# One first block instead of two, 8-bit work moved behind the first attention, a maximum for each head, and a last tile whose token shift and table load go another way

## The chip, the cores and the metric

The kernel runs on the 8 cores of one Trainium2 chip, one program for all of them. A core has TensorE (PE; its weight loads are shown apart as PEld), VectorE (DVE), ScalarE (ACT), GpSimd (POOL) and SyncE (SP, which here only issues transfers). Two cores share a batch entry: both compute all 1024 rows of the first attention, and each then carries five of the eight 128-row tiles through the rest. The metric is the device time of the slowest core, in microseconds. Before the change three runs gave 1049.04, 1049.9 and 1052.45 us, median 1049.9.

## The reference, cut to what matters

```python
x = L0_attn_x                                  # 4 x 1024 x 128
xn = layernorm(x)
x = x + L0_attn(xn) + L0_ffn(xn)               # 16 causal heads of 64; 8-bit linear layer
xn = layernorm(x)
x = x + L1_attn(xn) + L1_ffn(xn)

def L0_attn(x):                                # s = k q^T, causal, softmax over the last axis
    attn = softmax(where(causal, k @ q.T, -1e10) / 8)
    return sum over heads of (attn @ v) @ W_O[head]
def L0_ffn(x):
    return quantize_e4m3(x).astype(f16) @ quantize_e4m3(weight).astype(f16).T + bias
def L1_ffn(x):                                 # six layers
    for i in range(6):
        x = attn_layer(shift_tokens(x), ...) + x         # 16 heads, windows of 32
        x = ffn_layer(shift_tokens(x), ...) + x          # layernorm, a * gelu(gate), W2
    return x
def shift_tokens(t):                           # second half of the channels: one token later
    a, s = split(t, 2, -1)
    return concatenate([a, pad(s, one row ahead)[:-1]], -1)
```

`L1_attn` is a full attention of 16 heads of 8 channels. It is not touched.

## The kernel before, in words

The program is a row of blocks, each with one instruction stream for each engine; a barrier of all engines stands between two blocks.

1. `load_phase` (lines 70 to 135). SP issues all first loads on one queue: the 8-bit weights, the identity, `x` (512 KB, into `keep.xres`), the two bias rows spread over 128 partitions, the three weight matrices of the first attention (512 KB each), its mask, its output weights and a small table (`turn`). SP then waits for both biases. VectorE turns the 8-bit weights into `keep.w8` with 12 short operations. GpSimd clears two buffers.
2. `norm0_phase` (lines 145 to 298). Two groups of four 128-row tiles: statistics (VectorE), reciprocal root (GpSimd), normalisation (VectorE, line 199), transposes (TensorE, line 265), copy to `keep.xnT` (ScalarE, line 286); then the 8-bit layer on the same rows: two casts (VectorE), matmuls with `w8`, a cast (ScalarE), and `xres = y16 + xbias` (VectorE), where `xbias` is formed by GpSimd.
3. `causal_attention_phase` (lines 401 to 632). Eight pairs of heads. Every engine runs a list of pieces written out by hand (lines 301 to 353): a `HEAD` list for the first pair, a repeating list, a `TAIL` list. Piece names: `R`, `C`, `W` make queries, keys and values (TensorE), `S0` to `S7` the scores of eight row tiles (line 505, tile t has t+1 times 128 columns for each of two heads), `M` adds the mask to the diagonal and takes the row maximum of both heads in one reduction (VectorE, line 556), `E` takes the exponential of both heads (ScalarE, line 613), `N` and `A` divide by the row sum, `T` transposes (TensorE, line 516), `P` copies the transposes out, `V` multiplies with the values (line 528), `WO` with the output weights, `Y` adds to `xres`. The scores live in four banks of PSUM: tiles 4 to 7 each take all four, so `S5` waits for `E4`, `S6` for `E5`, `S7` for `E6`, and the next pair's `S0` for `E7`.
4. `norm1_phase`, `full_attention_phase`: the second norm and the full attention.
5. `local_phase` (lines 1416 to 1893). Six layers of five tiles make a stream of 30 steps, n = 0 to 29, again by lists. For a tile, `O` and `MID` end its local attention (`keep.y_mid`), `SD` has SP move the shifted half by two transfers within SBUF into `shifted`, `ST` takes the statistics of both halves, `RT` (GpSimd) the reciprocal root, `NO` normalises, `F` transposes, `FC` scales and copies, `HG` and `HA` are the matmuls with `W1` for the gate and for `a`, `G` the Gelu, `PR` the product, `E` the matmul with `W2`, `OUT` the sum. `G` on ScalarE waits for `HG`, loads the Gelu table, computes three pieces, and loads the table of the logarithm and exponential again:

```python
act.wait_ge(hg_mm, n + 1)
...
act.preload_act_table_set("gelu_and_others")
```

6. `output_phase` (lines 1896 to 1913): after another barrier one addition of 640 columns (line 1907) and one transfer of 320 KB.

## Time and profile before

| | |
|---|---|
| time, median of three runs | 1049.9 us |
| profiled execution, slowest core | 1051.32 us |
| its span, core 4 (first to last instruction) | 1049.5 us |
| spans of the eight cores | 1041.3 to 1049.5 us |
| busy on core 4: PE, DVE, ACT, POOL | 953.8, 819.6, 714.7, 435.0 us |
| weight loads of PE | 625.9 us |
| first block | 0 to 15.4 us |
| first norm with the 8-bit layer | 15.5 to 27.3 us |
| first attention | 28.1 to 323.1 us |
| second norm and full attention | 324 to 493 us |
| local phase | 493 to 1045.3 us |
| last addition and transfer | 1045.8 us to the end |

All rows are of core 4, the slowest. Times in a row are microseconds from the start of its span unless a unit stands there. "Idle before" is the time the engine stood still ahead of the row, with an arrow to what ended it. Busy times of TensorE are modelled, since matmuls overlap in the array: the distance between the starts of two groups is the safer figure.

### The profile page before, as it was taken

The page shows a single profiled execution, that of the slowest core. Times are in us where ns is not written, and L with a number is a line of the kernel's source. Part 1 is how long each engine was busy: PE and PEld are TensorE (multiplying, and loading weights), DVE is VectorE, ACT ScalarE, POOL GpSimd, SP SyncE. Part 2 cuts the span into 40 slices and gives each one's busy share as a digit, 9 for nine tenths or more (in the row PEclk, how much of TensorE's full clock was granted, in tenths as well). Part 3 has the DMA queues.
Part 4 walks back from the last instruction along what each step waited for, and adds up shares of the span by engine and source line. Part 5 has one row for each costly group of instructions (what it writes and reads, how often), then busy time and mean ns, then how long its engine had stood idle before and what let it go on. Part 6 is the DMA issues. An engine that isn't in the chain of part 4 may idle for free. (4 is left out here: it accounts for less than half of the span.)

```text
span 1049.5 us, 33769 instructions; the slowest of 8 cores (1041.3 to 1049.5 us)
## 1 busy us (share of the span) xinstructions
PE 953.8 (91%) x13315; PEld 625.9 (60%) x13315; DVE 819.6 (78%) x1606; ACT 714.7 (68%) x1390; POOL 435.0 (41%) x647
## 2 busy tenths in 40 slices
PE   1799999999985799998899999999999998999984
PEld 0456665666654234333467676777777676766773
DVE  4577787778775788880898989999999898989842
ACT  1576777677761278885567777777778686777763
POOL 2000000000002544303896767677777676666610
PEclk9899999999998599998899999999999999999996
DMA  4000000000000212200232334343433343413110
GB/s 111 1 1 1 2 1 2 1 2 1 2 1 11 68 56 74 73 4 1 52 97 62 98 87 109 86 120 88 109 85 105 85 107 85 107 49 84 45 46 14
DMA packets 47495, 55.86 MB, mean 53 GB/s; under 512 B 12654, under 2 KB 26732, under 8 KB 47340
## 3 DMA queue, kind: packets, MB, share of 16 engines
q1 hardware_dynamic: 47340, 53.71, 19.5%
q8 instruction: 107, 1.75, 0.7%
q14 instruction: 48, 0.39, 0.1%
HBM read 20.91 MB, written 0.33 MB: 20 GB/s over the span
## 5 line engine op out<-in xcount | busy, mean ns | idle before, releaser
L1552 POOL TENSOR_TENSOR lo_rot<-lo_by_cos,lo_by_sin 128x512 f32<-128x512 f32 x120 | 152.2, 1278 | 88.9 <-DVE lo_by_sin L1768 88.9
L758 POOL TENSOR_SCALAR n_var<-n_meanvar 128x4 f32<-128x4 f32 x2 | 0.8, 382 | 305.7 <-DVE n_meanvar L703 305.7
L1658 PE MATMUL lo_ps<-lo_wqk,lo_xT 128*128 128x512 f32 x240 | 119.5, 617 | 3.2 <-ACT lo_xT L1840 1.6
L1168 DVE TENSOR_REDUCE fa_row_max<-fa_ps 128x1 f32<-128x512 f32 x160 | 101.8, 685 | 23.9 <-PE fa_ps L1089 23.0
L613 ACT ACTIVATE ca_prob<-ca_ps,ca_neg_max 128x256 f32<-128x256 f32 (+7 forms) x128 | 93.9, 740 | 35.0 <-DVE ca_neg_max L556 35.0
L1575 POOL TENSOR_TENSOR lo_unit<-lo_rot,lo_rnorm 128x1024 f32<-128x1024 f32 x60 | 112.9, 1903 | 2.2 <-POOL lo_rnorm L1567 0.2
L1844 ACT ACTIVATE lo_square<-lo_ps 128x512 f32<-128x512 f32 x120 | 72.5, 606 | 43.2 <-PE lo_ps L1658 43.1
L1766 DVE TENSOR_TENSOR lo_by_cos<-lo_ps,lo_tables 128x512 f32<-128x512 f32 x120 | 81.7, 681 | 20.0 <-ACT lo_square L1844 20.0
L1203 ACT ACTIVATE fa_prob<-fa_ps 128x640 f32<-128x640 f32 x128 | 82.8, 704 | 14.3 <-PE fa_ps L1099 9.8
L516 PE MATMUL ca_ps<-ident,ca_prob 128*128 128x128 f32 x576 | 85.1, 282 | 5.7 <-issue 2.7
L516 PEld LDWEIGHTS ca_ps<-ident,ca_prob 128*128 128x128 f32 x576 | 63.2, 142 | 44.7 <-issue 31.6
L556 DVE TENSOR_REDUCE ca_neg_max<-ca_ps 128x2 f32<-128x256 f32 (+3 forms) x64 | 86.9, 1358 | 2.2
L505 PE MATMUL ca_ps<-ca_colT,ca_rowT 64*128 64x512 f32 (+3 forms) x384 | 78.3, 520 | 6.2 <-ACT ca_prob L613 6.1
L1668 PEld LDWEIGHTS lo_ps<-ident,lo_unit 128*128 128x128 f32 x480 | 57.1, 144 | 33.4 <-issue 25.9
L1772 DVE TENSOR_REDUCE lo_sumsq<-lo_square 128x8 f32<-128x512 f32 x120 | 73.5, 670 | 0.0
L528 PE MATMUL ca_ps<-ca_probT,ca_val 128*64 128x256 f32 (+1 forms) x640 | 69.3, 363 | 0.9 <-DVE ca_probT L563 0.9
L1668 PE MATMUL lo_ps<-ident,lo_unit 128*128 128x128 f32 x480 | 64.0, 278 | 3.2 <-POOL lo_unit L1575 3.1
L1875 ACT COPY lo_vrows<-lo_ps 128x512 f32<-128x512 f32 x60 | 34.8, 587 | 45.3 <-PE lo_ps L1663 43.5
L1658 PEld LDWEIGHTS lo_ps<-lo_wqk,lo_xT 128*128 128x128 f32 x240 | 41.7, 194 | 38.2 <-issue 32.4
L563 DVE COPY ca_probT<-ca_ps 128x512 f32<-128x512 f32 x80 | 50.6, 632 | 14.5 <-PE ca_ps L516 14.5
L1663 PE MATMUL lo_ps<-lo_wv,lo_xT 128*128 128x512 f32 x120 | 60.2, 600 | 0.0
L1089 PE MATMUL fa_ps<-fa_colT,fa_rows 64*128 64x512 bf16 x160 | 56.3, 429 | 3.5 <-ACT fa_colT L1213 1.8
(184 smaller groups left out, 2188.0 us busy)
## 6 DMA issues: line engine op xcount, KB each, us to landing
lo_vblocks<-lo_vrows SPq DMA_DIRECT2D x180, 128.0 KB
lo_vblocks<-lo_vrows SPq DMA_DIRECT2D x120, 64.0 KB
lo_wqk<-in_Wqk SPq DMA_DIRECT2D x48, 128.0 KB, 3.0
lo_wv<-in_Wv SPq DMA_DIRECT2D x24, 128.0 KB, 2.9
lo_wo<-in_Wo SPq DMA_DIRECT2D x24, 128.0 KB, 2.6
lo_w<-in_W SPq DMA_DIRECT2D x12, 170.5 KB
l_wqkv<-in_l_w SPq DMA_DIRECT2D x3, 512.0 KB, 10.0
ff_shifted<-y_mid SPq DMA_DIRECT2D x30, 31.8 KB
```

The costliest lines, as they stand in the source:

```text
L505: last = pe.matmul(sc[:, h, k:e], rowT[par][r, t * P:(t + 1) * P], colT[par][r, k:e], start=True, stop=True)
L516: last = pe.transpose(ps[:, T_BANK + g % 2, k * P:(k + 1) * P], prob[:, (TILES * n + t) % 3, h, j * P:(j + 1) * P], keep.ident[:])
L556: dve.tensor_reduce(neg_max[:, t, :], sc[:, :, 0:(t + 1) * P], AX.X, ALU.max, negate=True).then_inc(max_done, 1)
L613: last = act.activation(prob[:, (TILES * n + t) % 3, h, 0:(t + 1) * P], sc[:, h, 0:(t + 1) * P], ACT.Exp, bias=neg_max[:, t, h:h + 1], acc ...
L1168: dve.tensor_reduce(row_max[:, s, t, k, half:half + 1], shared(piece, n), AX.X, ALU.max).then_inc(reduced, 1)
L1203: act.activation(prob[:, j % 2, :, half * HALF_Q:(half + 1) * HALF_Q], ps[:, S_BANK + 2 * (u % 2):S_BANK + 2 * (u % 2) + 2, 0:HALF_Q], ACT ...
L1552: pool.tensor_tensor(rot[:, g].rearrange("p h d -> p (h d)"), by_cos[:, g], by_sin[:, g], ALU.add).then_inc(rot_done[g], 1)
L1575: pool.tensor_tensor(unit[:, a:b].rearrange("p c h d -> p (c h) d"), rot[:, a:b].rearrange("p c h d -> p (c h) d"), rnorm[:, s, 8 * a:8 * ...
L1658: pe.matmul(bank, tokens, wqk[ls][:, col:col + 512], start=True, stop=True).then_inc(qk_mm[c], 1)
L1668: last = pe.transpose(bank[:, j * P:(j + 1) * P], c[:, j * P:(j + 1) * P], keep.ident[:])
L1766: dve.tensor_tensor(oc, src, table(0, 0, LOC_HD), ALU.mult).then_inc(rot_parts[g], 1)
L1772: dve.tensor_reduce(sumsq[:, s, 8 * g:8 * g + 8], square[:, g].rearrange("p (h d) -> p h d", d=LOC_HD), AX.X, ALU.add).then_inc(sumsq_done ...
```

## The change

- `load_phase` goes away. Its loads move into `norm0_phase` and the first attention. `x` comes in two halves of four tiles, the first by SP's queue, the second by ScalarE's. SP then loads the identity, the columns of the first four head pairs of the three weight matrices (256 KB each), the raw 8-bit weights, the first bias and the mask. The other columns, the output weights, the second bias and `turn` are issued by SP inside the first attention.
- `norm0_phase` keeps statistics, root, normalisation, transposes and the copy to `xnT`. The identity's bf16 copy goes to ScalarE. GpSimd clears its buffers first and makes no `xbias` there.
- The 8-bit layer moves into `causal_attention_phase`: VectorE makes the four casts and the 12 weight operations ahead of its list, GpSimd makes `xbias` when both biases have come, and three pairs of pieces join the lists once: `L` (matmuls), `J` (ScalarE cast), `Q` (VectorE addition).
- `M` takes the maximum of each head by itself, and `E` waits for each head's own. All nine lists of the first attention and its bank table are new.
- Last step of the local phase, n = 29: `SD` is not issued. `F` first makes the shifted half by two matmuls with a shifted identity (`shift`, made at the start of the phase by GpSimd and ScalarE) into PSUM; then 20 matmuls on the bf16 identity whose result nobody reads (`keep_busy`), and 9 ahead of `E`.
- `G` loads the Gelu table ahead of its wait; the last step doesn't load the other table again.
- `output_phase` goes away: in the last layer `OUT` is followed by an addition of 128 columns, and SP sends each tile by itself.

```diff
-def load_phase(nc, keep, dram):
...
-                sp.wait_ge(biases, 32)
...
-def norm0_phase(nc, keep):
+def norm0_phase(nc, keep, dram):
...
+            @block.sync
+            def _(sp):
+                sp.dma_start(keep.xres[:, 0:NT, :], rows[:, 0:NT, :]).then_inc(x_loaded[0], 16)
+                sp.dma_start(keep.ident[:], dram["ident"]).then_inc(ident_loaded, 16)
+                for k in range(3):
+                    sp.dma_start(keep.l0_wqkv[:, k, first], dram["l0_w"][k][:, first]).then_inc(keep.l0_first, 16)
+                sp.dma_start(keep.w8_raw[:], dram["w8T"]).then_inc(keep.w8_loaded, 16)
+                sp.dma_start(keep.bias0[:], dram["bias0"].rearrange("(a c) -> a c", a=1).broadcast_to([P, P])).then_inc(keep.biases, 16)
+                sp.dma_start(keep.l0_mask[:], dram["mask0"]).then_inc(keep.mask_loaded, 16)
...
                 for g in range(NORM_STEPS):
-                    quantize(g)
-                    normalize(g + 2)
-                    widen(g)
-                    statistics(g + 3)
-                    if g > 0:
-                        result(g - 1)
-                result(NORM_STEPS - 1)
...
+                    statistics(g)
                 for g in range(NORM_STEPS):
+                    normalize(g)
...
+                act.dma_start(keep.xres[:, NT:2 * NT, :], rows[:, NT:2 * NT, :]).then_inc(x_loaded[1], 16)
+                act.wait_ge(ident_loaded, 16)
+                act.copy(keep.identb[:], keep.ident[:]).then_inc(keep.identb_done, 1)
...
+CA_ONCE = ("L0", "L1", "J0", "J1", "Q0", "Q1")
...
+            @block.gpsimd
+            def _(pool):
+                pool.wait_ge(keep.biases, 32)
+                for g in range(2):
+                    pool.tensor_tensor(xbias[:, g], keep.xres[:, g * NT:(g + 1) * NT, :],
...
-                pe.wait_ge(keep.l0_loaded, 16 * L0_LOADS)
+                pe.wait_ge(keep.l0_first, 48)
...
+                    elif piece[0] == "L":
+                        g = int(piece[1])
+                        pe.wait_ge(w8_done, 1)
+                        pe.wait_ge(x8b_done, g + 1)
+                        for j in range(NT):
+                            last = pe.matmul(bank[:, j * P:(j + 1) * P], x8b[:, g, j * P:(j + 1) * P], w8[:], start=True, stop=True)
+                        last.then_inc(l_mm[g], 1)
...
+                for g in range(2):
+                    dve.tensor_copy(x8[:, g], keep.xnT[:, g * NT * P:(g + 1) * NT * P], saturate=False).then_inc(x8_done, 1)
+                for g in range(2):
+                    dve.wait_ge(x8_done, g + 1)
+                    dve.tensor_copy(x8b[:, g], x8[:, g]).then_inc(x8b_done, 1)
+                dve.wait_ge(keep.w8_loaded, 16)
+                dve.tensor_scalar(small[:], keep.w8_raw[:], 128.0, -128.0, ALU.min, ALU.max).then_inc(w8_step, 1)
...
+                dve.wait_ge(keep.mask_loaded, 16)
...
-                        dve.tensor_reduce(neg_max[:, t, :], sc[:, :, 0:(t + 1) * P], AX.X, ALU.max, negate=True).then_inc(max_done, 1)
+                        for h in range(2):
+                            dve.tensor_reduce(neg_max[:, t, h:h + 1], sc[:, h, 0:(t + 1) * P], AX.X, ALU.max, negate=True).then_inc(max_done[h], 1)
...
-                        act.wait_ge(max_done, TILES * n + t + 1)
                         g = CA_CHUNKS[(t - 3) % TILES][-1]
                         at_least(act, t_filled[g % 2], chunk_count(n if t >= 3 else n - 1, g) + 1)
                         for h in range(2):
+                            act.wait_ge(max_done[h], TILES * n + t + 1)
...
+LO_KEEP = {("F", 29): 20, ("E", 29): 9}
+LAST = STREAM - 1
...
                     elif piece == "SD":
+                        if n == LAST:
+                            return
...
+                for t in range(QT):
+                    sp.wait_ge(summed, t + 1)
+                    sp.dma_start(rows[:, t], keep.xq[:, t]).then_inc(stored, 16)
...
+                pool.memset(shift[:], 0.0).then_inc(shift_made, 1)
...
+                    if piece == "F" and n == LAST:
+                        pe.wait_ge(mid_done, n + 1)
+                        pe.wait_ge(shift_made, 2)
+                        pe.matmul(turned, shift[:, 0:P], keep.y_mid[:, 1 + t, HALF:], start=True, stop=False)
+                        pe.matmul(turned, shift[:, P:2 * P], keep.y_mid[:, t, HALF:], start=False, stop=True).then_inc(turned_done, 1)
+                    if (piece, n) in LO_KEEP:
+                        keep_busy(pe, keep, ps[:, LO_BANK["T0"], HALF:], LO_KEEP[piece, n])
...
+                        if l == DEPTH - 1:
+                            dve.wait_ge(out_done, n + 1)
+                            dve.tensor_tensor(keep.xq[:, t], keep.xq[:, t], keep.y_in[:, 1 + t], ALU.add).then_inc(summed, 1)
...
+                act.wait_ge(shift_made, 1)
+                act.copy(shift[:, 1:1 + P], keep.ident[:]).then_inc(shift_made, 1)
                 act.preload_act_table_set("natural_log_exp_and_others")
...
+                        act.preload_act_table_set("gelu_and_others")
                         act.wait_ge(hg_mm, n + 1)
                         at_least(act, prod_done, 3 * n)
-                        act.preload_act_table_set("gelu_and_others")
...
-def output_phase(nc, keep, out):
```

For the first pair the new lists give this order. TensorE: R0 C0 S0 S1 R1 C1 S2 S3 T0 T1 L1 L0 S4 T2 W0 and on (before: R0 C0 C1 S0 S1 R1 S2 S3 T0 S4). ScalarE: after E3 come J1, J0, then A2. VectorE: M0 M1 N0 N1 M2 M3 N2 N3, and Q1, Q0 ahead of N4. In the repeating part the pieces are the same as before, in a somewhat shifted order.

## Rows read from the trace of the kernel before

**Rows 1.** Windows, core 4, loads (PE, PEld, DVE, ACT, POOL busy, clock, DMA share, GB/s).

```profile
2.00:3.00 1.00, 0.00 (x0) 0.00 (x0) 0.00 (x0) 0.00 (x0) 0.53 (x2) 1.00 0.50 133
...
4.00:5.00 1.00, 0.00 (x0) 0.00 (x0) 0.90 (x5) 0.00 (x0) 0.00 (x0) 1.00 0.82 232
```

**Rows 2.** DMA issues from 0 to 16 us: size, us to landing.

```profile
xres<-in_x SPq DMA_DIRECT2D x1, 512.0 KB, 9.0
```

**Rows 3.** Timeline, 0 to 36 us: start, duration, engine, line, operation, idle before.

```profile
3.33 0.22 DVE L118 TENSOR_SCALAR w_small<-w_raw 128x128 f32<-128x128 f32 x1
...
11.23 3.77 SPq L102 DMA_DIRECT2D turn<-in_turn  x1
...
15.49 0.87 DVE L187 BATCH_NORM_STATS2 n_stats<-xres 128x6 f32<-128x128 f32 x4 [9.57 <-PEq L89]
...
19.59 3.01 DVE L199 TENSOR_SCALAR n_xn<-xres,n_meanvar,n_rstd 128x128 f32<-128x128 f32 x4 [0.22 <-POOL n_rstd L244]
...
23.82 0.59 ACT L286 COPY xnT<-n_ps 128x512 f32<-128x512 f32 x1 [2.65 <-PE n_ps L265]
...
28.16 5.13 PE L487 MATMUL ca_ps<-xnT,l_wqkv 128*128 128x512 f32 x6 [2.17 <-PEq L296]
```

**Rows 4.** Normalisation by instruction, first norm: count, ns min/median/max, starts.

```profile
L199 DVE TENSOR_SCALAR n_xn<-xres,n_meanvar,n_rstd x8: 335/340/1303, 18.3 to 22.3; 128x128 f32<-128x128 f32 x8
```

**Rows 5.** Windows, causal stage, same columns as rows 1.

```profile
115.00:150.00 35.00, 34.43 (x242) 21.89 (x242) 27.29 (x47) 25.93 (x59) 0.00 (x0) 1.00 0.01 1
```

**Rows 6.** Timeline, TensorE, 115 to 153 us, pair 2 and start of pair 3.

```profile
115.75 1.95 PE L490 MATMUL ca_ps<-l_wqkv,xnT 128*128 128x128 f32 x16
...
129.78 0.60 PE L516 MATMUL ca_ps<-ident,ca_prob 128*128 128x128 f32 x4
130.21 1.02 PE L487 MATMUL ca_ps<-xnT,l_wqkv 128*128 128x512 f32 x2
131.07 0.60 PE L516 MATMUL ca_ps<-ident,ca_prob 128*128 128x128 f32 x4
...
145.13 3.46 PE L528 MATMUL ca_ps<-ca_probT,ca_val 128*64 128x256 f32 x32
...
150.74 1.95 PE L490 MATMUL ca_ps<-l_wqkv,xnT 128*128 128x128 f32 x16
```

**Rows 7.** Timeline, causal stage: maxima, exponentials and the next scores.

```profile
38.47 1.22 DVE L556 TENSOR_REDUCE ca_neg_max<-ca_ps 128x2 f32<-128x1024 f32 x1
...
204.07 2.29 DVE L556 TENSOR_REDUCE ca_neg_max<-ca_ps 128x2 f32<-128x2048 f32 x1
...
206.40 1.12 ACT L613 ACTIVATE ca_prob<-ca_ps,ca_neg_max 128x1024 f32<-128x1024 f32 x1 [1.63 <-DVE ca_neg_max L556]
...
208.75 0.93 PE L505 MATMUL ca_ps<-ca_colT,ca_rowT 64*128 64x128 f32 x8
```

**Rows 8.** Timeline, start of the local phase, ScalarE.

```profile
493.23 1.28 ACT L1831 ACT_TABLE_LOAD   x1 [2.93 <-PEq L979]
...
494.52 0.26 ACT L1839 COPY lo_xT<-lo_ps 64x128 f32<-64x128 f32 x1
```

**Rows 9.** Timeline, last tile, 1030 to 1050 us.

```profile
1031.06 0.83 PE L1740 MATMUL lo_ps<-lo_w,ff_prodT 128*128 128x128 f32 x6
...
1031.93 0.29 DVE L1824 TENSOR_TENSOR y_in<-lo_ps,ff_yb 128x128 f32<-128x128 f32 x1 [0.38 <-PE lo_ps L1740]
...
1035.45 0.23 DVE L1805 BATCH_NORM_STATS2 ff_stats<-y_mid 128x6 f32<-128x64 f32 x1 [3.23 <-DMA ff_shifted<-y_mid]
...
1037.79 0.45 PE L1728 MATMUL lo_ps<-ident,ff_xn 128*128 128x128 f32 x1 [5.89 <-DVE ff_xn L1813]
...
1040.52 1.28 ACT L1888 ACT_TABLE_LOAD   x1 [1.79 <-PE lo_ps L1735]
...
1043.33 1.62 PE L1740 MATMUL lo_ps<-lo_w,ff_prodT 128*128 128x128 f32 x6 [1.55 <-DVE ff_prodT L1819]
...
1046.69 0.40 SPq L1912 DMA_DIRECT2D out<-xq  x1
```

More of the change, by code:

```diff
@@ L30 @@
 L0_MASK = -1e10
-L0_LOADS = 5
+FIRST_PAIRS = 4
 DEPTH = 6
@@ L264, in flip @@
                     for j in range(NT):
[L265 removed]
+                        last = pe.transpose(ps[:, g, j * P:(j + 1) * P], xn[:, g, j, :], keep.ident[:])
                     last.then_inc(transposed, 1)
[L268 to L277 removed]
@@ L295, in norm0_phase @@
+                act.wait_ge(ident_loaded, 16)
+                act.copy(keep.identb[:], keep.ident[:]).then_inc(keep.identb_done, 1)
+                act.wait_ge(keep.identb_done, 1)
+                for g in range(NORM_STEPS):
+                    act.wait_ge(transposed, g + 1)
+                    act.copy(keep.xnT[:, g * NT * P:(g + 1) * NT * P], ps[:, g, :]).then_inc(xnT_done, 1)
     nc.clear_and_free_semaphores(taken)
@@ L382, in ca_sequence @@
             for piece, off in order:
-                if c + off == done[piece] and c + off < PAIRS:
+                if c + off == done[piece] and c + off < (1 if piece in CA_ONCE else PAIRS):
                     done[piece] += 1
@@ L485, in do @@
                         heads = slice(n * P, (n + 1) * P)
+                        if n == FIRST_PAIRS:
+                            pe.wait_ge(keep.l0_rest, 48)
                         if piece[0] in "RC":
@@ L1262, in build @@
             full_attention_phase(nc, keep)
-        local_phase(nc, keep)
-        output_phase(nc, keep, out)
+        local_phase(nc, keep, out)
 CHUNKS = ("Q0", "K0", "Q1", "K1")
@@ L1413, in make_table, with local_phase @@
                            ALU.mult).then_inc(self.tables_done, 1)
-def local_phase(nc, keep):
+def local_phase(nc, keep, out):
     with ExitStack() as ctx:
```

296 lines of the change are left out of this document (111 added, 185 removed), and 61 rows, old and new, of tables (CA_SCALAR, CA_SCALAR_HEAD, CA_SCALAR_TAIL, CA_TENSOR).

## The prediction

> **What bounds the kernel now.** I read the windows of the span first, then the timelines of its stages. They show three limits. At the start nothing computes until 15.49 us: the first statistics wait for a barrier, not for their rows [rows 3]. `x`, issued at 1.64 us, landed 9.0 us later, at 10.6 [rows 2], but SP had a last issue in hand until 11.23 + 3.77 = 15.00 [rows 3]; all engines waited for it. In the first attention TensorE is busy 34.43 of 35 us [rows 5]. At the end TensorE stands idle before nearly every step, and the last tile is a chain through all engines [rows 9].
>
> The first attention looks full on TensorE, but the timeline says something else. A pair lasts 150.74 - 115.75 = 34.99 us, from one group of value matmuls to the next pair's [rows 6]. For scores of tile 7 the maximum starts at 204.07 and takes 2.29, the exponential starts at 206.40 as soon as it has ended, its two heads take to 208.70, and the next pair's scores start at 208.75 [rows 7]. So scores, maximum, exponential and next scores are a closed ring with no slack at this link, and the links from tile 5 and 6 look alike; the lists fill TensorE's waits with transposes and value products. TensorE's own need is less than the period: by the starts of neighbouring groups a transpose takes (130.21 - 129.78)/4 = 0.108 us and a query or key group 0.86, a value matmul at most 3.46/32 = 0.108 [rows 6]. A pair has 72, 4 and 80 of them: 7.8 + 3.4 + 8.6 us. The scores (9.3), values (1.8) and output products (1.8), read in the same way over the 30 groups of that stretch, bring it to 32.7 us. Both limits, ring and engine, are near each other.
>
> **The start.** `x` and the identity are 0.59 MB. At the 133 to 232 GB/s of [rows 1], and from about 2 us on, they are in at 4.5 to 6.4 us, if the two halves share the engines and land together. I take 6, near the slower row, since all eight cores load at once; the far end is the 10.6 of before. From the statistics to the end of the copy of `xnT` it took 23.82 + 0.59 - 15.49 = 8.92 us [rows 3]. In there the second group's four normalisations took 3.01 us beside GpSimd's `xbias` [rows 3]; at the median of 340 ns four take 1.36 [rows 4], and `xbias` is no longer there: 7.3 us. The casts, matmuls and additions of the 8-bit layer that came after that copy are gone from here. A barrier costs about 15.49 - 15.00 = 0.5 [rows 3]. The attention then starts at 6 + 7.3 + 0.5 = 13.8 instead of 28.16: **-14.4 us** (-15.9 with `x` at 4.5, -9.8 at 10.6). Its weights, 0.77 MB behind `x`, are in at 8 to 12 us by the same rates, ahead of it.
>
> The Trainium skill ("Trainium Kernel Development and Optimization", Key Constraints) says that transfers issued by several engines run on the same 16 DMA engines and interleave, so that a second queue only saves time of issue. By that rule the two queues give 0.4 us and no bandwidth. No run so far has two queues; the sum above counts shared engines.
>
> **The moved 8-bit work.** VectorE has four casts and 12 weight operations ahead of its first mask. The 12 are as many operations of 0.22 us and a wait each as began at 3.33 [rows 3], 2.6 us; with the casts some 4.3. Its cover is TensorE's first six matmuls of 5.13 us [rows 3], of which the new order needs about the first four before the first scores, and ScalarE's copies. It just fits: zero, at most 1 if it doesn't. `L`, `J` and `Q` are 1.2 us on each of three engines, once, where the first pair is a ring with TensorE waiting: zero to 1.2. GpSimd's `xbias` now lies beside the first or second pair, and could stretch VectorE as it did in [rows 3]: zero to 1.6. Should the second bias come late, only `Q` waits, far behind.
>
> **A maximum for each head.** A reduction of 1024 columns takes 1.22 us [rows 7], of 2048 2.29: 0.15 fixed and 1.045 for 1024. With its own semaphore the first head's exponential of tile 7 can start 2.29 - 1.22 = 1.07 us earlier, and the second maximum (1.22) is ready when the first exponential (1.12) and its sum are out, so the ring is 1.07 shorter there. For tiles 4, 5, 6 the same line gives 0.67, 0.80, 0.94, and tile 3 adds 0.53: 4.0 us a pair. VectorE pays 8 x 0.15 = 1.2 a pair, on 27.3 of 35 busy [rows 5]. The ring alone would then need 31.0 us, but TensorE 32.7: from here TensorE is last. The bounds are 0 (the wait moves into TensorE's queue at once) and 34.99 - 32.7 = 2.3 us a pair. In fixed queues some waits always stay; I take two thirds, 1.5, and seven periods between eight pairs: **-10.5 us** (0 to -16). Behind the last value products of pair 7 no other pair fills TensorE, so the ring counts in full for tiles 5, 6 and 7: 0.80 + 0.94 + 1.07 = 2.8, and I leave 0.3 for the moved work: **-2.5 us** (-4 to +1.5).
>
> **The local phase.** Its start gets later: ScalarE's first table load takes 1.28 and its first copy follows 0.01 us behind [rows 8]; now a clearing by GpSimd and a 128-column copy stand ahead of that load, about 0.35 each: **+0.7 us**. In the middle, ScalarE comes to `G` with the gate long done, so loading first changes nothing there; the sums of single tiles are two VectorE operations of 0.29 in five steps, hidden except in the last two.
>
> **The last tile** [rows 9]. `ST` starts at 1035.45, after the two transfers. With matmuls of 64 columns instead (two short ones behind the product that runs 1031.06 + 0.83), VectorE is next: its `OUT` ends at 1031.93 + 0.29 = 1032.22, the added sum takes it to 1032.6. That is -2.85. `F` to the Gelu: 1037.79 to 1041.80, 4.0 us, with the load waiting for the matmuls at 1040.52. Now the load follows `FC`, which ends 0.95 after `F` starts; the Gelu comes 0.95 + 1.28 = 2.2 after `F`, and the gate's matmuls are ready by then: -1.8. The last product took 1.62 where the tile before took 0.83, the durations of 1.2 and 2.4 GHz; the idle-time matmuls should keep the upper level: -0.8. From its end (1044.95) to the transfer at 1046.69 lay 1.74 us with a barrier and an addition of 640 columns; now two additions of 0.29 and a wait: -1.0. Together **-6.4 us**. The 20 extra matmuls are some 2.2 us at 2.4 GHz (20 x 0.108, an estimate from [rows 6]) in a gap of 2.3; if the clock falls anyway, they take 4.3, `F` waits for them, 9 more hold up `E`, and only -2 stays.
>
> A table load, then, costs its 1.28 us here, with no gap before the next instruction [rows 8]. The Trainium skill ("ScalarE: Activation LUTs", What ACT_TABLE_LOAD costs) adds a drain of about 1380 ns to every switch. By that rule the early load would save 1.4 us more at the last tile; the row shows none, so the sum leaves it out.
>
> **The sum.** Against the profiled execution's 1051.3 us (1049.5 span and 1.8 around it): -14.4 - 10.5 - 2.5 + 0.7 - 6.4 = -33.1, 1018.2. That execution is 1.4 above the median of the runs, 1049.9, so I expect 1016.8: **1017 us**.
>
> **Rivals.**
> - TensorE is the bound already, as its 34.43 of 35 says, and the period stays at 35. Then the 10.5 are missing: 1027. For it: hardly any wait of TensorE shows in the stage. Against: 32.7 by starts, and the ring in [rows 7].
> - The rows of `x` still land at 10.6, because the loads behind them share their engines: 1021 with the rest as forecast, 1032 with both.
> - TensorE bounds nothing, and the ring alone sets the period, 31.0: 7 x 4.0 = 28 instead of 10.5, 999 us. The weight loads, 21.89 of 35 [rows 5], are what speaks for it, the 32.7 against. The Trainium skill ("Perfetto Trace Analysis", Identifying the Most-Contended Engine) would judge by those 63% rather than by matmul time.
> - Slower than before: the new order of the first attention leaves TensorE long enough idle that its granted clock falls to 1.2 GHz inside the stage. Each pair at that level costs up to 32.7 us more, and one whole pair eats all the gain: 1050, two 1082. For it: the last tile shows such a fall after idle time. Against: 1.00 through the whole window [rows 5], with 0.57 us idle in 35.
>
> **How the numbers follow.** The forecast (period 32.7 to 34.3, early start) has 0.66, for 1007 to 1023. The full TensorE or a late `x`, or both, 0.25, for 1021 to 1033. The ring alone 0.05; slower than before 0.04. Taking all terms at their best ends gives 1007, at their worst about 1041. The range 1006 to 1032 leaves out the two last cases and the worst corner. A time within 0.3% of 1049.9, about what a measurement can't tell from no change, would need nearly all of the loss case's price and no more: 0.01. Faster 0.95, slower 0.04.
>
> **What would show it.** The first scores' matmul at 12 to 16 us; the period between value groups (35 before) at 33 to 34, with the exponential starting about half a reduction after the mask; a first copy of the local phase 2 us after its barrier instead of 1.3; `ST` of the last tile within 1.5 us of `MID`, the Gelu 2.2 after `F`, the last product under 1 us. A period of 35 or a start after 18 us would prove the sum wrong.

## The result, and the profile of the changed kernel

| | before | after |
|---|---|---|
| time, median of four | 1049.5 us | 1018.8 us |
| profiled execution | 1051.32 us | 1018.27 us |
| its span, slowest core | 1049.5 us (core 4) | 1016.5 us (core 2) |
| spans of the eight cores | 1041.3 to 1049.5 | 1007.2 to 1016.5 |

The ratio is 0.9695, with a 95% interval of 0.9678 to 0.9713. The forecast was 1017 us, with 1006 to 1032. Ratios and stages are read from executions whose cores kept one level of granted clock: one of the four of the changed kernel took 1130.8 us, with 0.82 to 0.83 granted on half of the cores, and is not in the ratio, and of the last run below only stretches outside such a fall (0.81 for 159 us on four cores) are read.

Where the time went in the profiled execution, stage by stage in microseconds, as the median of the eight cores and on the core that ended last (`W2` is the second matrix of the feed-forward layer, its product the piece `E`):

| stage | before, median | after, median | difference | slowest to slowest |
|---|---|---|---|---|
| until the first matmul of the first attention | 28.2 | 12.8 | -15.4 | -16.2 |
| first attention | 294.95 | 280.66 | -14.3 | -14.0 |
| second norm, full attention | 169.9 | 169.9 | 0 | +0.1 |
| local phase until the `W2` product of step 28 | 535.9 | 535.4 | -0.5 | +2.9 |
| from there to the last sum | 15.62 | 8.95 | -6.7 | -6.7 |
| last sum to the end of the span | 2.82 | 1.98 | -0.8 | +0.9 |
| sum | | | | -33.0 |

So the sum of the forecast, -33.1, was met on the slowest core, but not term by term: the start, the first attention and the last tile gave 3.0 us more than forecast, and the slowest core lost 3.2 us in places that had no term in the sum (2.2 of them in the local phase behind its start). In the mean of the eight cores the local phase lost only 0.6, which is its start.

The start. This is the timeline of the changed kernel, core 2, 0 to 14 us (start, duration, engine, line, operation, idle before):

```profile
0.72 0.48 ACTq L155 DMA_DIRECT2D xres<-in_x  x1
0.73 0.45 SPq L101 DMA_DIRECT2D xres<-in_x  x1
...
4.12 0.87 DVE L128 BATCH_NORM_STATS2 n_stats<-xres 128x6 f32<-128x128 f32 x4 [4.12 <-DMA xres<-in_x]
...
8.30 1.11 DVE L136 TENSOR_SCALAR n_xn<-xres,n_meanvar,n_rstd 128x128 f32<-128x128 f32 x4 [0.22 <-POOL n_rstd L119]
...
10.62 0.58 ACT L161 COPY xnT<-n_ps 128x512 f32<-128x512 f32 x1 [0.62 <-PE n_ps L150]
...
11.99 2.90 PE L391 MATMUL ca_ps<-xnT,l_wqkv 128*128 128x512 f32 x3 [1.40 <-PEq L163]
```

The statistics now wait for their rows (the releaser is the DMA, no longer a sequencer as in [rows 3]). The normalisation of four tiles takes 1.11 us, not 3.01. From the end of the copy, 11.20, to the first matmul it is 0.79 us. Four cores start at 12.0 us, four at 13.5 to 14.3. No run takes the start apart piece by piece; its parts are read from this timeline.

The first attention. The period from one pair's first scores to the next is 33.35 us on every core for five of the seven distances, before 34.98; the first is 33.2 instead of 34.7 in the median, the last 33.71 instead of 34.40. These are the two rows of TensorE's timeline that show it, core 2, and between them the links of the ring at tile 7:

```profile
145.88 0.43 DVE L490 TENSOR_TENSOR ca_ps<-ca_ps,l_mask 128x256 f32<-128x256 f32 x1 [0.84 <-PE ca_ps L416]
146.35 2.36 DVE L493 TENSOR_REDUCE ca_neg_max<-ca_ps 128x1 f32<-128x1024 f32 x2
147.67 1.11 ACT L561 ACTIVATE ca_prob<-ca_ps,ca_neg_max 128x1024 f32<-128x1024 f32 x1 [0.62 <-DVE ca_neg_max L493]
...
148.77 1.11 ACT L561 ACTIVATE ca_prob<-ca_ps,ca_neg_max 128x1024 f32<-128x1024 f32 x1
...
150.12 0.93 PE L416 MATMUL ca_ps<-ca_colT,ca_rowT 64*128 64x128 f32 x8
...
183.47 0.93 PE L416 MATMUL ca_ps<-ca_colT,ca_rowT 64*128 64x128 f32 x8
```

The first exponential starts 1.32 us after the maxima begin, where it took 2.33 [rows 7]; the second starts without a wait. In the windows view TensorE has no idle time left, where it had 0.57 us in 35 [rows 5]:

```profile
128.00:161.35 33.35, 33.35 (x242) 22.05 (x240) 27.71 (x54) 25.84 (x59) 0.00 (x0) 1.00 0.01 1
```

The start of the local phase, timeline of ScalarE and GpSimd, core 2. The clearing and the copy of the shift matrix stand ahead of the table load, and the first copy comes 1.92 us after TensorE's first matmul of the phase instead of 1.26:

```profile
463.14 0.31 POOL L1507 MEMSET ff_shift<- 128x256 f32 x1 [12.39 <-POOLq L927]
...
463.49 0.30 ACT L1808 COPY ff_shift<-ident 128x128 f32<-128x128 f32 x1 [3.27 <-POOL ff_shift L1507]
463.81 1.28 ACT L1809 ACT_TABLE_LOAD   x1
465.10 0.26 ACT L1817 COPY lo_xT<-lo_ps 64x128 f32<-64x128 f32 x1
```

The last tile, timeline of core 2:

```profile
1003.85 0.83 PE L1710 MATMUL lo_ps<-lo_w,ff_prodT 128*128 128x128 f32 x6
1004.05 0.29 DVE L1772 TENSOR_TENSOR y_mid<-lo_ps,y_in 128x128 f32<-128x128 f32 x1 [1.61 <-PE lo_ps L1694]
...
1004.91 2.35 PE L47 MATMUL lo_ps<-identb 128*128 128x256 bf16 x20
...
1005.25 0.22 DVE L1774 BATCH_NORM_STATS2 ff_stats<-y_mid 128x6 f32<-128x64 f32 x1
1005.39 0.21 DVE L1779 BATCH_NORM_STATS2 ff_stats<-lo_ps 128x6 f32<-128x64 f32 x1
...
1007.61 0.30 PE L1698 MATMUL lo_ps<-ident,ff_xn 128*128 128x128 f32 x1 [0.36 <-DVE ff_xn L1786]
...
1008.43 1.28 ACT L1864 ACT_TABLE_LOAD   x1
...
1009.73 0.87 ACT L1868 ACTIVATE ff_gelu<-lo_ps,lo_b 128x128 f32<-128x128 f32 x3
...
1011.23 0.91 PE L1710 MATMUL lo_ps<-lo_w,ff_prodT 128*128 128x128 f32 x6
...
1012.50 0.29 DVE L1800 TENSOR_TENSOR xq<-xq,y_in 128x128 f32<-128x128 f32 x1
```

From the end of `MID` (`y_mid`) to the statistics it is 0.91 us (3.9 before), from `F` to the Gelu 2.12 (4.03), the last product takes 0.91 (1.62), and from its end to the transfer's issue it is about 0.7 (1.74) [rows 9].

### The profile page after: what moved, and what is told of

Same layout as the page of the kernel before. It is cut to its first block, busy times and chain, and to the rows that moved or that the text cites. A ratio compares the mean times of both kernels' runs of the same rounds, so it can differ in the third digit from the quotient of the medians.

```text
span 1016.5 us, 33897 instructions; the slowest of 8 cores (1007.2 to 1016.5 us)
## 1 busy us (share of the span) xinstructions
PE 949.3 (93%) x13348; PEld 629.8 (62%) x13348; DVE 821.8 (81%) x1673; ACT 712.5 (70%) x1391; POOL 434.5 (43%) x648
## 4 chain that ended last, share of the span: by engine, by line
PE 42%; DVE 5%; issue 3%; ACT 2%; POOL 1%; DMA 0%; POOLq 0%; DVEq 0%; SPq 0%; ACTq 0%
PE lo_ps L1628 9%; PE lo_ps L1633 5%; PE lo_ps L1694 5%; PE lo_ps L1638 4%; PE lo_ps L1679 4%; PE lo_ps L1659 4%; PE lo_ps L1705 4%; PE lo_ps L1686 3%; PE lo_ps L1666 2%; PE lo_ps L1710 2%; DVE lo_sumsq L1742 1%; PE lo_ps L1647 1%; DVE lo_by_cos L1736 1%; DVE lo_by_sin L1738 1%; PE lo_ps L1698 1%
## 5 line engine op out<-in xcount | busy, mean ns | idle before, releaser
L1151 ACT ACTIVATE fa_prob<-fa_ps 128x640 f32<-128x640 f32 x128 | 82.8, 704 | 14.3 <-PE fa_ps L1047 9.8
L493 DVE TENSOR_REDUCE ca_neg_max<-ca_ps 128x1 f32<-128x256 f32 (+7 forms) x128 | 91.0, 753 | 2.2
L416 PE MATMUL ca_ps<-ca_colT,ca_rowT 64*128 64x512 f32 (+3 forms) x384 | 75.2, 510 | 4.0 <-ACT ca_prob L561 3.2
L1694 PE MATMUL lo_ps<-lo_wo,lo_zT 128*128 128x128 f32 x480 | 59.8, 279 | 0.0
```

The costliest lines, as they stand in the source:

```text
L493: dve.tensor_reduce(neg_max[:, t, h:h + 1], sc[:, h, 0:(t + 1) * P], AX.X, ALU.max, negate=True).then_inc(max_done[h], 1)
L1694: last = pe.matmul(bank[:, 0:P], zT[:, j // QUAD, (j % QUAD) * P:(j % QUAD + 1) * P], wo[ls][:, j, :], start=(j == 0), stop=(j == PAIRS - 1))
```

## The experiments

Unless another reference is named, the reference is the changed kernel, and stage times are medians of the eight cores. Lines of the diffs that only follow from those shown are left out (`...`).

**Is it the split maxima?** One maximum for both heads again, all else as changed:

```diff
-                        for h in range(2):
-                            dve.tensor_reduce(neg_max[:, t, h:h + 1], sc[:, h, 0:(t + 1) * P], ...).then_inc(max_done[h], 1)
+                        dve.tensor_reduce(neg_max[:, t, :], sc[:, :, 0:(t + 1) * P], ...).then_inc(max_done[0], 1)
```

> The changed kernel with one maximum for both heads again; the new order of the first attention stays. Theory A (the split opens the ring): the first exponential of a tile again waits for the reduction of both heads, the exponential of tile 7 starts some 1 us later against its mask, and the period between the groups of value matmuls goes from 33.35 back to about 35.0 us; 7 x 1.65 and some 2 in the last pair, so 1031 to 1033 us against 1018.8. Theory B (the new order did it, or TensorE alone bounds): the period stays within 0.3 of 33.35, VectorE is even 1.2 us a pair less busy, and the time is 1017 to 1020.

Measured: period 35.30 us, first attention 299.6 instead of 280.7, ratio to the kernel before 0.9885 (0.9862 to 0.9907), 1038 us. TensorE's groups of scores now show what releases them (lines view, TensorE, 120 to 190 us: busy time, mean ns, idle before):

```profile
L416 PE MATMUL ca_ps<-ca_colT,ca_rowT 64*128 64x512 f32 (+3 forms) x96 | 18.7, 509 | 3.3 <-ACT ca_prob L560 3.3
```

Theory A holds. The stage lost 19 us, some 5 more than expected: the new order, without the split, is slower than the old order was (35.30 against 34.98).

**Is it the split alone?** The kernel before with the two reductions and two semaphores, the old order:

```diff
-                        dve.tensor_reduce(neg_max[:, t, :], sc[:, :, 0:(t + 1) * P], AX.X, ALU.max, negate=True).then_inc(max_done, 1)
+                        for h in range(2):
+                            dve.tensor_reduce(neg_max[:, t, h:h + 1], sc[:, h, 0:(t + 1) * P], AX.X, ALU.max, negate=True).then_inc(max_done[h], 1)
```

> The kernel before with a maximum for each head and nothing else changed; its order of the first attention stays. Theory A: the period goes from 34.99 to about 33.4 us, seven periods and the last pair give 11 to 14, so 1036 to 1040 us against 1049.5. Theory B (the gain lies in the new order): the period stays at 34.5 to 35, and the time at 1046 to 1050. Theory C (both are needed, since pieces queued behind the wait stand where the old order wants them): 34 to 34.5, 1041 to 1046.

Measured: period 34.78, ratio 0.9985 (0.9973 to 0.9997), 1048 us; the whole stage takes 291.6 us instead of 294.95, as the first period is shorter too. That is theory B's number. Yet the wait that the split was made for is almost gone. The waits view, 120 to 190 us (engine, what waited, releaser: us in total, times, longest), has first for the kernel before and then for this one:

```profile
ACT ca_prob L613 <- DVE ca_neg_max L556: 9.7, 10, 1.6
...
PEld ca_ps L505 <- ACT ca_prob L613: 2.3, 6, 0.8
```

```profile
ACT ca_prob L615 <- DVE ca_neg_max L558: 3.2, 6, 0.7
```

Scores no longer wait for an exponential, and the period falls by 0.2. By the starts of neighbouring matmuls TensorE loses 0.70 us behind the output products, 0.43 among the transposes, 0.2 at the scores and 0.07 behind the value groups, compared with the changed kernel: 1.4 us a pair, all of the difference of 34.78 to 33.35. So it is both parts together that bring the 1.63, which is the reason that theory C gave. For these places the profile names no releaser. For the largest the timeline shows what was late (core 0): `T` waits for `N` and `A` of its tile, and the transposes behind the output products start 0.1 us after the end of `A`, ScalarE's division of the 768 columns that they read. In the kernel before it is the same, 0.70 us too.

```profile
161.54 0.94 ACT L607 ACTIVATE ca_prob<-ca_prob,ca_rden 128x768 f32<-128x768 f32 x1
162.58 0.63 PE L517 MATMUL ca_ps<-ident,ca_prob 128*128 128x128 f32 x4 [0.45 <-issue]
```

The old order thus puts these transposes behind a piece that isn't ready for them; for the other places that is argued, not shown.

**What bounds the period now?** First less work for TensorE, then a shorter ring:

```diff
-                            for j in range(4):
+                            for j in range(4 if n == 0 else 1):
...
-                        for k in range(4):
+                        for k in range(4 if n == 0 else 1):
```

> The changed kernel, where pairs 1 to 7 leave out three of four matmuls of every value group and of every output product, so that TensorE has 3/4 x (1.78 + 1.78) = 2.7 us less to do in a pair and every other engine the same. Theory A (TensorE itself bounds the period now): 33.35 falls to 30.7, or to the 31 where the ring closes. Theory B (the ring through maximum and exponential still bounds): the period stays within 0.3 of 33.35, and TensorE shows the 2.7 us as idle time.

```diff
-... sc[:, h, 0:(t + 1) * P], AX.X, ...
+... sc[:, h, 0:(t + 1) * P // (2 if t >= 4 else 1)], AX.X, ...
```

> The changed kernel with the maxima of tiles 4 to 7 over the first half of their columns, so each head's reduction falls from 0.78 to 1.18 us to some 0.45 to 0.65: the ring gets 1.7 us shorter in a pair, VectorE has 3.4 less. Theory A (TensorE bounds): the period stays within 0.3 of 33.35. Theory B (the ring bounds): it falls by 1.5 or more, to below 31.9, and the whole by 10 us or more.

Measured: with shorter maxima the period stays at 33.35, though the exponential's wait for them falls from 3.2 to 0.8 us in 70 (1019.1 us). With less for TensorE it falls to 32.20, by 1.15 of the 2.7 taken away (1012.1 us). Windows view, 120 to 190 us, first with shorter maxima, then with less for TensorE:

```profile
120.00:190.00 70.00, 70.00 (x503) 46.53 (x504) 51.30 (x116) 54.74 (x128) 0.00 (x0) 1.00 0.01 1
```

```profile
120.00:190.00 70.00, 68.53 (x471) 42.11 (x471) 59.99 (x121) 56.47 (x132) 0.00 (x0) 1.00 0.00 1
```

TensorE bounds the period of 33.35, and what lies behind it closes at 32.2: there TensorE waits again, and the lines view names the copies of the transposes on VectorE, not the maxima:

```profile
L427 PE MATMUL ca_ps<-ident,ca_prob 128*128 128x128 f32 x159 | 23.6, 278 | 1.4 <-DVE ca_probT L500 0.9
```

**What does the moved 8-bit work cost?** Its pieces, casts, weight operations and bias sums taken out:

```diff
-                if c + off == done[piece] and c + off < (1 if piece in CA_ONCE else PAIRS):
+                if c + off == done[piece] and c + off < (0 if piece in CA_ONCE else PAIRS):
...
-                    dve.tensor_copy(x8[:, g], ...)
...
-                    pool.tensor_tensor(xbias[:, g], ...)
```

> The changed kernel without the 8-bit layer: the casts and weight operations ahead of VectorE's list, the matmuls, casts and additions L, J, Q and GpSimd's bias sums are left out, the rest stays in place. Reference of the changed kernel: the first attention lasts 279.9 to 281.8 us on the eight cores, median 280.7. Theory A (the moved work lies beside waits of the first pair, as forecast): the stage gets 0 to 1 us shorter, 279.7 to 280.7. Theory B (the second addition of 1.28 us holds up N5, the bias sums stretch VectorE to 1.39 where 0.35 is usual, and the first pair is a ring): 2 to 4 us shorter, 276.7 to 278.7.

Measured: first attention 280.71 us against 280.66 (277.6 to 281.5 on the cores against 279.9 to 281.8). The moved work is free within that spread, though the trace of the changed kernel shows the bias sums of GpSimd (20.12 to 22.66 us) beside a normalisation that takes 1.39 us on VectorE where 0.35 is usual, and ScalarE idle 2.84 us behind the second addition.

**Does the second queue bring anything?**

```diff
                 sp.dma_start(keep.xres[:, 0:NT, :], rows[:, 0:NT, :]).then_inc(x_loaded[0], 16)
+                sp.dma_start(keep.xres[:, NT:2 * NT, :], rows[:, NT:2 * NT, :]).then_inc(x_loaded[1], 16)
...
-                act.dma_start(keep.xres[:, NT:2 * NT, :], rows[:, NT:2 * NT, :]).then_inc(x_loaded[1], 16)
```

> The changed kernel with both halves of x on SP's queue, the second right behind the first and ahead of the identity. Reference: the first matmul of the first attention starts at 12.0 us on four cores and at 13.5 to 14.3 on four. Theory A (the queues share the same engines, so a second queue saves only the issue): 0.4 to 0.8 us later, 12.4 to 15.1. Theory B (a second queue brings bandwidth of its own): the second half lands 1.5 us or more later, 13.5 to 16.

Measured: the first attention starts at 12.55 us against 12.78, from 11.5 to 12.8 on the cores against 12.0 to 14.3. Not even the issue is lost. The timeline of core 0:

```profile
0.73 0.44 SPq L101 DMA_DIRECT2D xres<-in_x  x1
1.23 0.50 SPq L102 DMA_DIRECT2D xres<-in_x  x1
...
3.61 0.87 DVE L129 BATCH_NORM_STATS2 n_stats<-xres 128x6 f32<-128x128 f32 x4 [3.61 <-DMA xres<-in_x]
...
5.97 0.87 DVE L129 BATCH_NORM_STATS2 n_stats<-xres 128x6 f32<-128x128 f32 x4 [1.07 <-DMA xres<-in_x]
```

On one queue the first half is there at 3.6 and the second at 6.0; on two they landed 0.4 us apart, at 4.1 and 4.5 on core 2 and at 6.3 and 6.7 on core 0. The first half earlier and the second later is as good here, as VectorE has work in between.

**The last tile, piece by piece.** Reference 8.95 us from the product of step 28 to the last sum.

```diff
-                        if n == LAST:
-                            return
...
-                        pe.matmul(turned, shift[:, 0:P], keep.y_mid[:, 1 + t, HALF:], start=True, stop=False)
-                        pe.matmul(turned, shift[:, P:2 * P], keep.y_mid[:, t, HALF:], start=False, stop=True).then_inc(turned_done, 1)
```

> The changed kernel with the two transfers for the shifted half of the last tile again in place of the two matmuls; keep-busy matmuls and early table load stay. Reference: from the start of the last-but-one W2 product to the end of the last sum 8.9 us on all eight cores (14.2 and an addition of 1.4 with its barrier before). Theory A (the forecast's term of 2.85): 11.7 to 12.1. Theory B (the transfers also leave TensorE idle so long that the clock falls): 13 to 14.5, with a last product of 1.6 us. Theory C (the transfers are hidden anyway): 8.9.

Measured: 13.6 us, 4.7 more. Theory B's time, but the last product is 0.83, not 1.6. Timeline of core 0:

```profile
1005.08 0.29 DVE L1764 TENSOR_TENSOR y_mid<-lo_ps,y_in 128x128 f32<-128x128 f32 x1 [1.13 <-PE lo_ps L1686]
...
1009.27 0.23 DVE L1768 BATCH_NORM_STATS2 ff_stats<-ff_shifted 128x6 f32<-128x64 f32 x1 [2.76 <-DMA ff_shifted<-y_mid]
...
1012.56 2.90 PE L1697 MATMUL lo_ps<-ff_xnT,lo_w 128*128 128x128 f32 x12 [0.64 <-ACT ff_xnT L1851]
...
1014.22 0.87 ACT L1857 ACTIVATE ff_gelu<-lo_ps,lo_b 128x128 f32<-128x128 f32 x3 [0.50 <-PE lo_ps L1697]
1015.25 2.02 PE L47 MATMUL lo_ps<-identb 128*128 128x256 bf16 x9
...
1017.11 0.83 PE L1702 MATMUL lo_ps<-lo_w,ff_prodT 128*128 128x128 f32 x6
```

The statistics of the second half come 2.85 us later after `MID` than in the changed kernel (3.90 to 1.05), as much as the forecast's term. The other 1.9 are the clock, which the windows of core 0 give as 0.50 (1.2 GHz) from 1011 to 1017 us, after TensorE had stood idle for two transfers: the gate matmuls take 2.90 instead of 1.56, and the nine keep-busy matmuls, 2.02 instead of 1.15, hold up the product behind them.

```diff
-LO_KEEP = {("F", 29): 20, ("E", 29): 9}
+LO_KEEP = {}
```

> The changed kernel without the 29 keep-busy matmuls at the last tile. Same reference, 8.9 us on all cores, last product 0.91 us. Theory A (they keep the clock, as forecast): the clock falls in the gap, the last product takes 1.6 us and the gate matmuls twice as long: 9.6 to 11. Theory B (the gap is too short for a fall, and F only waits behind them): 8.4 to 8.9, product still 0.9.

Measured: 10.3 us, 1.35 more; the last product takes 1.62 on six cores and 0.91 on two, the gate matmuls 2.1 to 2.9. Theory A. The timeline of core 2:

```profile
1006.45 2.90 PE L1705 MATMUL lo_ps<-ff_xnT,lo_w 128*128 128x128 f32 x12 [0.64 <-ACT ff_xnT L1862]
...
1010.40 1.62 PE L1710 MATMUL lo_ps<-lo_w,ff_prodT 128*128 128x128 f32 x6 [1.05 <-DVE ff_prodT L1792]
```

```diff
-                        act.preload_act_table_set("gelu_and_others")
                         act.wait_ge(hg_mm, n + 1)
                         at_least(act, prod_done, 3 * n)
+                        act.preload_act_table_set("gelu_and_others")
```

> The changed kernel with the Gelu table loaded behind the wait for the gate again. Reference: last tile 8.95 us from the product of tile 28 to the last sum, Gelu 2.11 us after F. Theory A (the load is simply moved from behind to beside the gate matmuls): Gelu 2.9 to 3.3 us after F, last tile 9.8 to 10.2, nothing else. Theory B (every switch of table adds a drain of some 1.4 us beyond the 1.28 of the load): the last tile 11 us or more.

Measured: 10.0 us, 1.05 more, the Gelu 3.16 after `F`. Theory A. In the timeline of core 0 the load begins when the gate is done, and the Gelu follows 0.02 us behind it:

```profile
1007.69 0.30 PE L1698 MATMUL lo_ps<-ident,ff_xn 128*128 128x128 f32 x1 [0.35 <-DVE ff_xn L1786]
...
1009.55 1.28 ACT L1866 ACT_TABLE_LOAD   x1 [1.07 <-PE lo_ps L1705]
...
1010.85 0.87 ACT L1868 ACTIVATE ff_gelu<-lo_ps,lo_b 128x128 f32<-128x128 f32 x3
```

**A better end?** What the slowest core lost in the local phase behind its start lies in steps 27 and 28: from product to product they took 14.35 and 13.40 us, on the slowest core of before 12.64 and 12.06. There the granted clock falls on core 2 and not on core 0, which needed 36.4 us from the product of step 25 to that of step 28 where core 2 needed 41.2 (windows of core 2; the clock is the figure behind the POOL column):

```profile
980.00:990.00 10.00, 7.54 (x41) 6.92 (x41) 3.15 (x11) 6.13 (x10) 0.77 (x2) 0.66 0.01 2
990.00:996.00 6.00, 3.19 (x144) 2.82 (x142) 3.34 (x10) 0.97 (x2) 0.87 (x3) 1.00 0.07 19
996.00:1003.00 7.00, 6.30 (x30) 6.17 (x31) 1.91 (x7) 4.88 (x8) 0.37 (x1) 0.51 0.07 19
```

Two runs side by side, the changed kernel as it is and one with the same cure for more steps:

> The changed kernel unaltered, as the yardstick for the two runs beside it: 1017 to 1021 us; the stages as before, with a first attention of 280 to 282 us, first copy of the local phase 1.92 us after its first instruction, last tile 8.95 us.

```diff
-LO_KEEP = {("F", 29): 20, ("E", 29): 9}
+LO_KEEP = {("F", 29): 20, ("E", 29): 9, ("TZ1", 28): 6, ("Z0", 29): 6, ("TZ1", 29): 10}
+TURNED = STREAM - 2
...
-                    if piece == "F" and n == LAST:
+                    if (piece, n) in (("F", LAST), ("T1", LAST)):
+                        u = LAST if piece == "F" else TURNED
...
+                    if (piece, n) == ("T0", LAST):
+                        keep_busy(pe, keep, bank, 16)
...
-                act.copy(shift[:, 1:1 + P], keep.ident[:]).then_inc(shift_made, 1)
...
+                        if n == QT:
+                            act.wait_ge(shift_made, 1)
+                            act.copy(shift[:, 1:1 + P], keep.ident[:]).then_inc(shift_made, 1)
```

> The changed kernel with three edits of the local phase: the last tile but one takes its shifted half by two matmuls too, 38 more keep-busy matmuls stand in TensorE's gaps of steps 28 and 29, and ScalarE copies the shift matrix after the first Gelu of layer 1 instead of ahead of its first table load. Theory A (the clock dips of the last 30 us cost time, and VectorE's statistics of tile 28, which wait 1.9 us for their transfers, hold up the normalisation of tile 29): no dip between 975 and 1005, products E27 to E28 in 9.5 to 11 us where the changed kernel has 10.9 without and 12 to 13.4 with a dip, first copy 0.6 earlier; 3 to 5 us together on the slowest core, 1013 to 1016 us. Theory B (TensorE's extra matmuls hold up what is queued behind them, and the dips are hidden behind VectorE and ScalarE): 1017 to 1021.

Measured: the changed kernel again 1018.3 us, ratio 0.9699 (0.9672 to 0.9726); the other, called two_tiles below, 1015.0, ratio 0.9675 (0.9652 to 0.9698). The intervals overlap, so 3 us are likely and not shown by the times. The stages agree with it: the first copy of the local phase comes 0.66 us earlier, and the product of step 28 follows that of step 27 in 10.6 us on all cores, where the changed kernel beside it needed 10.9 to 13.4. From step 26 to 27 it is 11.5 to 15.8, no better than 10.9 to 14.4. There something else is at work. TensorE's timeline, core 2 of the changed kernel, in the value product of step 28, which comes just ahead of the product of step 27:

```profile
978.35 1.44 PE L1679 MATMUL lo_ps<-lo_vblocks,lo_probT 64*32 64x64 f32 x125 [0.88 <-ACT lo_probT L1847]
981.80 0.30 PE L1679 MATMUL lo_ps<-lo_vblocks,lo_probT 64*32 64x64 f32 x3 [2.01 <-issue]
```

TensorE stops in the middle of a group, 3 matmuls before its end, and nothing releases it that the profile shows. On seven of eight cores it stops at this very matmul, for 1.4 to 2.3 us, and in other steps at other fixed ones (2, 13, 17, 21), at the same matmul on each core that stops there. On all seven a 16 KB packet of the queue "q8 instruction", of which the span has 108, began 0.3 to 0.9 us before TensorE fell idle. The kernel before has such stops too, in value products of steps 2 to 20. So I took two_tiles, without its 16 keep-busy matmuls ahead of `T0` of step 29, and shifted TensorE's instructions by 128 short ones (64 weight loads, 64 matmuls) in a place where it stands idle:

```diff
+                for k in range(64):
+                    pe.matmul(ps[:, V_BANK, 0:64], keep.identb[:], keep.identb[:, 0:64], start=True, stop=True)
                 flip(0)
                 flip(1)
```

> The kernel two_tiles without the 16 keep-busy matmuls ahead of T0 of step 29, and with 64 short matmuls that nobody reads (128 instructions for TensorE) in its first wait of the second norm, where it stands idle 8 us. In the changed kernel and in two_tiles, TensorE stops for 1.6 to 2.7 us inside the value product of tile 28, on most cores and always behind 125 of its 128 matmuls, while a 16 KB packet of instructions is on its way. Theory A (the place hangs on where TensorE's instruction stream is fetched next): the stop moves to 61 matmuls or out of that group, and other groups have theirs at other places; where it goes, E27 follows E26 by some 11 us instead of 13, and the time is 1012 to 1016 us. Theory B (that product waits there for data or for a neighbour): the stop stays behind 125, with 1.6 us or more, and the time is 1015 to 1018.

Measured: all stops have moved. On all eight cores there is none in step 28, and one in the value product of step 29, behind 116 of 128, for 2.0 to 2.3 us. Core 4:

```profile
979.28 1.47 PE L1681 MATMUL lo_ps<-lo_vblocks,lo_probT 64*32 64x64 f32 x128 [0.88 <-ACT lo_probT L1847]
...
990.98 1.37 PE L1681 MATMUL lo_ps<-lo_vblocks,lo_probT 64*32 64x64 f32 x116 [0.22 <-ACT lo_probT L1847]
994.33 0.33 PE L1681 MATMUL lo_ps<-lo_vblocks,lo_probT 64*32 64x64 f32 x12 [1.98 <-issue]
```

Theory A: the stop belongs to a place in TensorE's stream of instructions, not to that product's data. Where it left, step 27 took 11.3 us on four of the cores; where it came, step 28 took 12.9 to 14.2 instead of 10.6, to which the missing keep-busy matmuls may add. So nothing was won: 1020 us.

A run made for another question shows the same more cleanly. Without the 8-bit work TensorE has 8 matmuls less ahead of the local phase, and its stops come 9 matmuls later: behind 120 and 127 of steps 13 and 17, where the changed kernel has 111 and 118. The stop of step 28 thereby falls out of the value product on every core, and step 27 takes 10.9 to 11.0 us on all eight, where the changed kernel needs 10.9 to 14.4. So the stop, with what follows it, costs step 27 up to 3.5 us. Of the versions whose result is complete two_tiles is the fastest.

## Why the prediction came out right, and where it did not

- **Start, -14.4: right in kind, 1 to 2 us too small.** Measured -15.4 in the median, -16.2 on the slowest core. The mis-sized term is the landing of `x`, put at 6 us near the slower row of [rows 1]: on four cores the statistics began at 4.1 to 4.2 us, on the other four at 5.6 to 6.4. That the core that ended last was one of the early four is chance. From there to the end of the copy it was 7.08 where 7.3 was forecast, and the barrier 0.79 for 0.5. The rule of the Trainium skill ("Trainium Kernel Development and Optimization", Key Constraints) that a second queue saves only time of issue agrees with the run with one queue; here even that 0.4 us was worth nothing.
- **Moved 8-bit work, zero: right**, by the run without it (0.05 us). The signs that it might cost, a stretched normalisation and late additions, were real and off the path.
- **Period, -1.5 a pair: measured -1.63, with the steps behind it mis-sized.** I put TensorE's need at 32.7, and took two thirds of the 2.3 between 32.7 and 34.99 because some waits always stay. In fact no wait stayed, and the need is 33.35: the 72 transposes of a pair take 8.8 us, not 7.8, mostly since TensorE loses 0.09 us behind each group of them that scores or value products follow, and the queries and keys 3.65, not 3.4; scores and value products were 0.5 less than summed. The need 0.65 too low and 0.8 of waits that did not stay nearly cancel, so the close hit of this term is luck. The ring was put at 31.0; the limit behind TensorE closes at 32.2, through the copies of the transposes. (The price of a reduction is written there as 1.045 us for 1024 columns; the rows give 1.07, and the terms use that.) That TensorE is the bound, which I gave as the reason, is shown by the pair of runs with less for TensorE and less for the ring. The rival that TensorE was full before fell on the period of 33.35, the one by which the ring alone decides on the unchanged 33.35 with half the maxima. The seven distances together gave -10.25 in the mean of the cores, for -10.5: the first gave 1.4, the last 0.7.
- **What I had not weighed: the order.** The prediction gave the whole gain to the split maxima. Alone they gave 0.2 of 1.63 us a pair, and the new order alone lost 0.3. The sentence "the wait moves into TensorE's queue at once", which I had as the lower bound of zero, is nearly what happens in the old order. The period was forecast rightly for the change as a whole, not for the cause that the prediction named.
- **First and last pair, -2.5.** From the scores of the last pair to the end of the stage it took 42.4 instead of 45.0: -2.6 (on two cores of before 47.6). The first pair also got shorter, by some 1.7 us in the mean to the second pair's scores; the forecast has only a 1.5 there as one of its seven periods. The whole stage: -14.3 for -13.0.
- **Local start, +0.7: +0.66.**
- **Last tile, -6.4: right, and near in each part.** Measured -6.7 to the last sum, and a landing that changed besides. Statistics -3.0 (-2.85), Gelu -1.9 (-1.8), last product -0.7 (-0.8), output -1.06 up to the issue (-1.0). Undone one by one, the parts are worth more or less than their terms, since they share the clock: 4.7 for the transfers, 1.35 for the keep-busy matmuls, 1.05 for the early load. The load came as forecast without a drain: by the Trainium skill ("ScalarE: Activation LUTs", What ACT_TABLE_LOAD costs), which adds a drain of about 1380 ns to every switch of table, the late load would have cost some 1.4 us more (an estimate from that figure); the trace does not agree, as the Gelu follows the load 0.02 us behind.
- **Missed: 3.1 us in steps 27 and 28 and 0.9 in the last landing, on the slowest core.** "In the middle, ScalarE comes to `G` with the gate long done, so loading first changes nothing there" is all that the forecast says of these steps; the loading of TensorE's own instructions has no term in it. In the changed kernel a stop for them fell into step 28 on seven cores, and on six of the seven the granted clock fell to 0.5 for 3.4 or 6.8 us around its end. How much of this the change brought is open: the kernel before had such clock falls in its last 45 us on every core, without a stop there. In the mean of the cores the three steps from product 25 to 28 took 38.9 us, before 38.2, and 38.1 in the second profile of the changed kernel, where the slowest core passed them in 37.2 and had lost its time at a stop in step 21. So the terms that gave 3.0 us more and the losses of 3.2 without a term cancelled on the core that happened to be the slowest; the forecast's 1 to 2 us from the measured time are luck in part.

## What to carry over

A wait that the profile names as the longest can be taken away and leave the period as it was, if the queue behind it was written for that wait: change the wait and the order together, and test each alone. Before pricing a ring against an engine, take the engine's need from a stretch with no waits in it, with what it loses between groups. And at the end of this kernel, where every engine waits for every other, keeping the last tile's matmuls at the upper clock was worth 1.35 us.

## What the hardware showed that I had not expected

In groups of 128 short matmuls (1.44 us) TensorE stops for 0.9 to 2.5 us (once 3.1) at places that depend on how many instructions stand before them, each time with a 16 KB packet of the queue "q8 instruction" that began within 1.8 us of the stop's start. That it has run out of instructions there fits all of this; no row says so. The Trainium skill ("Advanced Engine Details and Errata", ISA Cache) says that a line of the instruction cache is 16 KB, 256 instructions; the trace agrees, with 13,348 weight loads and as many matmuls to 108 packets, 247 to each.

The last transfer can meet such a packet. The result of the last tile is 64 KB; SP waited 1.2 us for it on core 0 and 2.9 on core 2 (waits view of SP, core 2), where a packet of instructions of 1.4 us started 3.0 us before the end of the span:

```profile
SPq L1455 <- DMA out<-xq: 2.9, 1, 2.9
```

In the profiles of the changed kernel and of all its variants, 96 cores in all, 25 cores needed more than 3 us from the last sum to the end, and every one of them shows such a packet 2.4 to 3.1 us before the end. Nine cores with such a packet needed only 1.9 to 2.2, so it can miss the transfer; the 62 without one needed 1.9 to 2.0. Where TensorE has another number of instructions, the packet comes elsewhere: without the keep-busy matmuls all eight cores met it and needed 3.1 to 3.9, while in two_tiles, in the run with 128 instructions more and in the one with less for TensorE no core had a packet in its last 9 us, and all needed 2.0. In the kernel before, where the last transfer is 320 KB and took 2.8 on all cores, no core has one there either. No run moves the packet and nothing else, so the cause is nearly shown, not quite.
